# Attention's p turned by plain transposes with y divided by row sums at its end, a new table of planned positions, the relu experts in channel form, and norms moved to ScalarE

## The chip, the cores and the metric

The kernel runs on one core of a Trainium2 chip. The metric is the device time of one execution in microseconds, as the median of several runs. One more execution was recorded by the hardware profiler; the trace is of that one.

## The reference, cut to what matters

Four layers, each of a graph step and a dense step, over 16 graphs of 512 nodes with 128 channels. Every step is `x = x + step(layernorm(x))`.

```
layer 0: graph attention (softmax over adj), then a mamba2 block (chunks of 128)
layer 1: adj @ (x @ W) + b,                  then top-1 of 32 small experts
layer 2: conv over 17 taps + exp(-distance) message passing + GRU gates,
         then attention (4 heads, 2 kv heads) and top-2 of 8 swiglu experts
layer 3: layer_norm, adj @ h @ W_rel + b_rel + h @ W_root, relu,
         then top-2 of 16 relu experts and a last layer norm
```

The two places that the change computes in another way are these:

```
scores = jnp.where(causal, q @ k.T / sqrt(HD), -1e30)      # (head, t, s)
att = jax.nn.softmax(scores, axis=-1)
y = einsum('bhts,bhsd->bhtd', att, v)

h = relu(x @ w1[e] + b1[e]);  out = h @ w2[e] + b2[e]       # per chosen expert
y = x + sum of top_w * out
out = (y - mean) / sqrt(var + 1e-5) * gamma + beta
```

The attention is causal over the 512 nodes of each graph.

## The kernel before, in words

The program is a row of blocks; within each, the five engines run their own lists of instructions in order and meet at semaphores.

1. The **first phase** (`first_phase`) takes every graph through layers 0 to 2 up to the routing of the swiglu experts. A graph has six stages on each engine (`gat_*`, `mamba_*`, `gcn_*`, `top1_*`, `gru_*`, `attn_*`) and a tail (`tail_*`) that computes each token's two experts and scatters its row twice into a table in HBM (`moe_in`). Graph g uses buffer set `u = g % 2` (`work[u]`, the four PSUM banks `PS[u]`), so two graphs are under way: while one is in its attention, the next is in its mamba block. Each stage is a generator that yields between steps. The order in which an engine takes the steps of the graphs is set by a table of numbers, `START`, and a distance between graphs, `APART`: step k of graph g is sorted by `g * APART + START[k]`. The numbers only rank the steps; no engine waits for a time.
2. `table_phase` builds a table of jobs (a job is 128 rows of one expert), `swiglu_experts` runs 136 of them. GpSimd returns the result rows by an indirect DMA into `moe_back`.
3. The **second phase** (`second_phase`) does layer 3's graph step and the routing of its experts in four lanes of buffers (`lane_buffers`), with its own table `SECOND`.
4. `relu_experts` runs 144 jobs of layer 3's experts through the helper `experts_phase`, which it shares with the swiglu experts: turn the rows (L1932), first matmul with x as the stationary operand (L1939), turn the hidden rows (L1948), relu and bias on ScalarE (L2060), second matmul (L1955 bias, L1957), copy out on VectorE (L2009), indirect DMA on GpSimd (L1990).
5. The **last phase** (`last_phase`) adds the two returned rows of each token, and norms; its table is `LAST`.

**Attention before.** For each of four row tiles t: TensorE makes the scores (L1347) and adds the causal mask (L1349); VectorE takes the maxima (L1460); ScalarE makes exp and the row sums (L1409); VectorE takes the reciprocals of the sums (L1467); GpSimd writes a 128x128 identity scaled by the reciprocals, called `shares` (L1519); TensorE turns p by a matmul with it (L1356), which also divides by the row sums; VectorE and ScalarE copy half of it each out of PSUM (L1470, L1414); TensorE multiplies with v (L1365); VectorE copies y (L1473). Behind the last tile comes the output matmul (L1371).

**The second phase before.** VectorE applies both norms (`centred`, L1580). GpSimd computes the reciprocal roots (L1740 for two norms at once, L1744 for the third) and scatters each token's row for its first and its second expert (`k` of 0 and 1, four tiles each, L1284). The row's address is written into the same buffer (`addressed`, L1281), so the scatter for k = 1 first waits until that of k = 0 has landed.

**The last phase before.** VectorE does all but the reciprocal root: combine (L1586), statistics, `b.xh + beta` (L1769), centre (L1580), times gamma (L1775), add (L1777).

## Time and profile before

| what | value |
|---|---|
| three runs | 3628.41, 3647.77, 3601.84 us (median 3628.41) |
| profiled execution | 3599.84 us, span 3598.0 us |
| busy: TensorE, VectorE, ScalarE, GpSimd | 2773.6, 2024.9, 1310.9, 1215.8 us |
| first phase | 38 to 2537 us |
| swiglu experts | 2568 to 2897 us |
| second phase | 2897 to 3211 us |
| relu experts | 3247 to 3472 us |
| last phase | 3472 us to the end |

The borders of the stages are read from where the instructions of each begin and end. The stretches between them build the tables of jobs. "Busy" is the time in which an engine executes; an engine whose instructions are taken in order also loses the time in which its next one waits. The granted clock is a share of TensorE's full 2.4 GHz: 1.00 is 2.4 and 0.50 is 1.2 GHz, and a value between is a stretch with both. An fp32 matmul is two instructions in the trace, a transpose is one.

### The profile page before, as it was taken

The numbers are of one execution on the slowest core, as the hardware profiler recorded it, in microseconds if no ns is written. First come the engines' busy times: TensorE is split into PE (matmuls) and PEld (weight loads), VectorE is DVE, ScalarE is ACT, GpSimd is POOL, SyncE is SP. The second block draws the span as 40 slices with busy tenths as digits, with TensorE's granted clock in tenths as the row PEclk, the third lists the DMA queues.
The fourth block names the chain that finished last, engine by engine and source line by source line (L and its number), as shares of the span: only waits on it lengthen the run. The fifth ranks groups of instructions, "written<-read, shape, count | busy, mean of one in ns | idle before, by whom it ended". The sixth has DMA issues, their size and how long they took to land. (4 is left out here: it accounts for less than half of the span.)

```text
span 3598.0 us, 49395 instructions
## 1 busy us (share of the span) xinstructions
PE 2773.6 (77%) x15862; PEld 1927.0 (54%) x15862; DVE 2024.9 (56%) x6095; ACT 1310.9 (36%) x3394; POOL 1215.8 (34%) x1295
## 2 busy tenths in 40 slices
PE   2789788897888978889888798885499945629950
PEld 2456556565565655655556555553388833317740
DVE  4456555566555565565656656532355567744459
ACT  1244343443443334344344344332255511104520
POOL 3122323323233232332422324212244436645641
PEclk8789898898898989889789898887699977769975
DMA  3000101101010010000100100000322165433335
GB/s 100 12 12 1 36 1 36 34 3 36 1 36 34 2 36 3 34 34 2 36 4 33 34 2 33 16 6 10 98 59 58 45 189 158 127 104 90 86 99 165
DMA packets 198376, 171.25 MB, mean 48 GB/s; under 512 B 21496, under 2 KB 163787, under 8 KB 197484
## 3 DMA queue, kind: packets, MB, share of 16 engines
q1 hardware_dynamic: 180973, 134.38, 12.5%
q0 software_dynamic: 17152, 33.73, 2.8%
q8 instruction: 133, 2.18, 0.2%
q14 instruction: 118, 0.97, 0.1%
HBM read 115.84 MB, written 53.75 MB: 47 GB/s over the span
## 5 line engine op out<-in xcount | busy, mean ns | idle before, releaser
L1990 POOL DMA_INDIRECT moe_back<-work x280 | 275.1, 983 | 319.3 <-DVE work L2009 243.6
L1939 PE MATMUL PS<-experts,work 128*128 x832 | 271.8, 435 | 0.5 <-ACT work L2043 0.3
L484 POOL TENSOR_TENSOR rstd<-var,minus_half 128x4 f32<-128x4 f32 x96 | 97.1, 1011 | 497.1 <-DVE var L462 497.1
L1356 PE MATMUL PS<-work 128*128 128x128 f32 x1280 | 201.6, 323 | 63.3 <-POOL work L1519 63.3
L1356 PEld LDWEIGHTS PS<-work 128*128 128x128 f32 x1280 | 185.2, 230 | 87.3 <-POOL work L1519 76.7
L1957 PE MATMUL PS<-experts,work 128*128 (+1 forms) x1392 | 211.1, 282 | 0.1
L1409 ACT ACTIVATE work<-PS,sm 128x128 f32<-128x128 f32 (+3 forms) x256 | 131.6, 526 | 209.0 <-DVE sm L1461 209.0
L1957 PEld LDWEIGHTS PS<-experts,work 128*128 128x128 f32 (+1 forms) x1392 | 177.5, 191 | 3.7 <-issue 0.6
L1519 POOL TENSOR_TENSOR work<-ident,sm 128x256 f32<-128x256 f32 x128 | 84.4, 659 | 235.7 <-DVE sm L1467 235.3
L1939 PEld LDWEIGHTS PS<-experts,work 128*128 128x128 f32 x832 | 137.6, 192 | 33.3 <-issue 3.0
L2024 DVE SCALAR_TENSOR_TENSOR work<-work,PS 128x341 f32<-128x341 f32 x136 | 69.6, 512 | 144.3 <-ACT work L2016 142.3
L1932 PE MATMUL PS<-ident,work 128*128 128x128 f32 x280 | 78.5, 281 | 92.6 <-DMA work<-moe_in 91.9
L1284 POOL DMA_INDIRECT moe_in<-sent,sent_to x128 | 136.2, 1064 | 38.3 <-issue 28.9
L1505 POOL TENSOR_TENSOR den<-den,minus_half 128x4 f32<-128x4 f32 x16 | 16.3, 1018 | 387.0 <-DVE den L1435 387.0
L624 POOL TENSOR_TENSOR work<-work,adjT 128x512 f32<-128x512 f32 x64 | 98.5, 1567 | 135.1 <-DVE work L579 135.1
L1284 POOL DMA_INDIRECT moe_in<-work,experts x128 | 127.9, 999 | 43.0 <-issue 29.8
L915 POOL TENSOR_TENSOR work<-work 128x509 f32<-128x509 f32 (+2 forms) x48 | 65.3, 1361 | 218.7 <-ACT work L747 216.2
L1014 PE MATMUL PS<-xT,e_w 128*128 128x512 f32 x192 | 134.8, 791 | 0.6 <-ACT work L1035 0.6
L1035 ACT ACTIVATE work<-PS,e_b 128x512 f32<-128x512 f32 x128 | 87.8, 687 | 122.5 <-PE PS L1015 122.5
L1024 PE MATMUL PS<-e_w,work 128*128 128x128 f32 x1024 | 131.3, 281 | 0.0
L1460 DVE TENSOR_REDUCE sm<-PS 128x2 f32<-128x256 f32 (+3 forms) x128 | 104.9, 820 | 42.4 <-PE PS L1349 42.4
L1948 PE MATMUL PS<-ident,work 128*128 128x128 f32 (+1 forms) x696 | 125.3, 278 | 1.5 <-DVE work L2009 1.4
(455 smaller groups left out, 7140.4 us busy)
## 6 DMA issues: line engine op xcount, KB each, us to landing
adjT<-in_adj_t_dram SPq DMA_DIRECT2D x24, 1024.0 KB, 8.2
work<-moe_in SPq DMA_DIRECT2D x280, 64.5 KB, 1.8
adjT<-in_adj_dram SPq DMA_DIRECT2D x16, 1024.0 KB
work<-moe_back SPq DMA_DIRECT2D x64, 256.0 KB, 4.2
experts<-in_adj_t_dram SPq DMA_DIRECT2D x8, 1024.0 KB, 8.4
moe_back<-work POOLq DMA_INDIRECT x280, 2.3
carry_x<-x SPq DMA_DIRECT2D x16, 256.0 KB, 2.3
carry_x<-experts SPq DMA_DIRECT2D x16, 256.0 KB, 2.3
```

Of the source, the lines that this page charges most:

```text
L484: nc.gpsimd.tensor_tensor(rstd[u][:], var[u][:], minus_half[:], ALU.pow).then_inc(S[f"rstd{u}"], 1)
L624: nc.gpsimd.tensor_tensor(e, e, adjT[u][:, it, :], ALU.add).then_inc(S["gat_masked"], 1)
L1014: nc.tensor.matmul(PS[u][:, b, :], e1_w1[:, q, :], xT[u][:], start=True, stop=False)
L1024: mm = nc.tensor.matmul(PS[u][:, 1, cols(t)], work[u][:, q, cols(t)], e1_w2[:, q, :], start=False, stop=(q == G1 - 1))
L1284: nc.gpsimd.indirect_dma_start(out=moe_in, out_offset=bass.IndirectOffsetOnAxis(ap=to[:, t, k:k + 1], axis=0), in_=rows[:, t, :], in_offse ...
L1356: mm = nc.tensor.matmul(PS[u][:, h, cols(s)], work[u][:, 7 + h, cols(s)], shares(u)[:, h, :], start=True, stop=True)
L1409: ins = nc.scalar.activation(work[u][:, 7 + h, 0:w], PS[u][:, h, 0:w], ACT.Exp, scale=HDA ** -0.5, bias=sm[u][:, 1 + t, h:h + 1], accum_ou ...
L1460: ch.link(nc.vector.tensor_reduce(sm[u][:, 5, pair], PS[u][:, pair, 0:w], AX.X, ALU.max))
L1939: mm = nc.tensor.matmul(PS[j % 2][:, 1 + b, 0:hidden], chan_at(j), w(expert[j]), start=True, stop=True)
L1948: mm = nc.tensor.transpose(PS[j % 2][0:w, 3, cols(f)], work[j % 2][:, 8 + (j // 2) % 2, P * f:P * f + w], ident[:])
L1957: mm = nc.tensor.matmul(PS[j % 2][:, 3, 3 * P:4 * P], work[j % 2][0:w, 10 + (j // 2) % 2, cols(f)], down(expert[j], f, w), start=(f == 0 a ...
L1990: nc.gpsimd.indirect_dma_start(out=moe_back, out_offset=bass.IndirectOffsetOnAxis(ap=rows_in_at(j)[:, P:ROW].bitcast(I32), axis=0), in_=ro ...
```

## The change

- **Attention.** p is turned by a plain transpose with the identity (L1357 of the new kernel), so GpSimd's `shares` and the eight reciprocals per graph go. y stays undivided. Behind the last row tile, one reciprocal of all 16 row sums is taken, 16 small matmuls turn it (L1372), and VectorE multiplies y by it (L1484) before the output matmul (now L1378).
- **Tables.** `START`, `APART`, `SECOND`, `SECOND_APART`, `LAST` and `LAST_APART` have new numbers.
- **Second phase.** ScalarE applies both norms as `scale * x + bias`; VectorE computes the biases (`shifts`, `shift`).
- **Relu experts.** They have a phase of their own. The weights become the stationary operand, copied by VectorE into a fixed place (L2161), and the hidden values come out with channels on the partitions, so nothing is turned behind the first matmul. The copy of x goes from ScalarE to VectorE (L2166); relu and bias read PSUM on ScalarE.
- **Last phase.** ScalarE centres; GpSimd adds beta and multiplies by gamma.
- **First phase, GpSimd.** One `yield` fewer in `gat_gpsimd`.

```diff
-                    pe.wait_ge(S["a_shares"], by_pair(g, t, q))
+                    pe.wait_ge(S["a_p"], by_pair(g, t, q))
                     for h in (2 * q, 2 * q + 1):
                         for s in range(t + 1):
-                            mm = nc.tensor.matmul(PS[u][:, h, cols(s)], work[u][:, 7 + h, cols(s)], shares(u)[:, h, :],
-                                                  start=True, stop=True)
+                            mm = nc.tensor.transpose(PS[u][:, h, cols(s)], work[u][:, 7 + h, cols(s)], ident[:])
                     mm.then_inc(S["a_p_turned"], 1)
                 yield
                 pe.wait_ge(S["a_pT_dve"], at(g, t, T))
...
                 mm.then_inc(S["a_pv"], 1)
+            yield
+            pe.wait_ge(S["a_recip"], at(g))
+            for t in range(T):
+                for h in range(NHA):
+                    mm = nc.tensor.matmul(PS[u][HDA * h:HDA * (h + 1), 2, cols(t)],
+                                          recip_at(u)[:, t, h:h + 1].to_broadcast([P, HDA]), ident[:], start=True, stop=True)
+            mm.then_inc(S["a_recip_turned"], 1)
...
-                    pair = slice(2 * q, 2 * q + 2)
-                    yield
-                    dve.wait_ge(S["a_p"], by_pair(g, t, q))
-                    nc.vector.reciprocal(sm[u][:, 6, pair], sm[u][:, 1 + t, 4 + 2 * q:6 + 2 * q]).then_inc(S["a_recip"], 1)
                 yield
                 dve.wait_ge(S["a_p_turned"], by_pair(g, t, 0))
                 nc.vector.tensor_copy(turned_heads(u, 0, t), turned_ps(u, 0, t)).then_inc(S["a_pT_dve"], 1)
-                yield
-                dve.wait_ge(S["a_pv"], at(g, t, T))
-                nc.vector.tensor_copy(work[u][:, 5, cols(t)], PS[u][:, 0, 0:P]).then_inc(S["a_y"], 1)
+                if t < T - 1:
+                    yield
+                    dve.wait_ge(S["a_pv"], at(g, t, T))
+                    nc.vector.tensor_copy(work[u][:, 5, cols(t)], PS[u][:, 0, 0:P]).then_inc(S["a_y"], 1)
+            yield
+            dve.wait_ge(S["a_p"], by_pair(g, T - 1, 1))
+            nc.vector.reciprocal(recip_at(u), sm[u][:, 1:1 + T, 4:4 + NHA]).then_inc(S["a_recip"], 1)
+            yield
+            dve.wait_ge(S["a_pv"], at(g, T - 1, T))
+            ch.link(nc.vector.tensor_copy(work[u][:, 5, cols(T - 1)], PS[u][:, 0, 0:P]))
+            dve.wait_ge(S["a_recip_turned"], at(g))
+            nc.vector.tensor_tensor(work[u][:, 5, :], work[u][:, 5, :], PS[u][:, 2, :], ALU.mult).then_inc(S["a_y"], 1)
             yield
             dve.wait_ge(S["a_out"], at(g))
...
-                for q in PAIRS:
-                    yield
-                    if t > 0:
-                        pool.wait_ge(S["a_p_turned"], by_pair(g, t - 1, q))
-                    pool.wait_ge(S["a_recip"], by_pair(g, t, q))
-                    nc.gpsimd.tensor_tensor(shares(u, q), ident[:].unsqueeze(1).to_broadcast([P, 2, P]),
-                                            sm[u][:, 6, 2 * q:2 * q + 2].unsqueeze(2).to_broadcast([P, 2, P]), ALU.mult)\
-                        .then_inc(S["a_shares"], 1)
 
         def tail_gpsimd(pool, ch, g):
...
                 act.wait_ge(S["r_base"], g - LANES + 1)
-            for t in range(T):
-                ins = nc.scalar.activation(b.xh[:, t, :], b.x[:, t, :], ACT.Identity, bias=b.shift[:, t:t + 1],
+                act.wait_ge(S["r_sum"], g - LANES + 1)
+            for t in range(T):
+                ins = nc.scalar.activation(b.h[:, t, :], b.x[:, t, :], ACT.Identity, bias=b.shifts[:, 1, t:t + 1],
+                                           scale=b.rstd[:, 1, t:t + 1])
+            ins.then_inc(S["r_norm"], 1)
+            yield
+            for t in range(T):
...
             nc.scalar.activation(b.sum, b.bank[:, 1, :], ACT.Copy).then_inc(S["r_sum_sb"], 1)
+            yield
+            act.wait_ge(S["e3_shift"], g + 1)
+            if g >= LANES:
+                act.wait_ge(S[f"scattered{g % LANES}"], 16 * 2 * T * (g // LANES))
+                act.wait_ge(S[f"h_out{g % LANES}"], 16 * (g // LANES))
+            for t in range(T):
+                ins = nc.scalar.activation(b.sent[:, t, 0:P], b.x[:, t, :], ACT.Identity, bias=b.shift[:, t:t + 1],
+                                           scale=b.rstd[:, 0, t:t + 1])
...
             dve.wait_ge(S["r_rstd"], g + 1)
-            for t in range(T):
-                m = ch.mark(centred(b.h, b, 1, t))
-            nc.vector.scalar_tensor_tensor(out=b.shift, in0=b.mv[:, :, 0], scalar=-1.0, in1=b.rstd[:, 0, :],
+            nc.vector.scalar_tensor_tensor(out=b.shifts, in0=b.rstd, scalar=-1.0, in1=b.mv[:, :, 0].unsqueeze(1).to_broadcast([P, 2, T]),
                                            op0=ALU.mult, op1=ALU.mult).then_inc(S["r_shift"], 1)
-            ch.wait(m)
+            yield
+            dve.wait_ge(S["r_norm"], g + 1)
...
-            if g >= LANES:
-                dve.wait_ge(S[f"scattered{lane}"], 16 * 2 * T * (g // LANES))
-                dve.wait_ge(S[f"h_out{lane}"], 16 * (g // LANES))
-            for t in range(T):
-                ins = centred(b.sent[:, :, 0:P], b, 0, t)
-            ins.then_inc(S["sent"], 1)
+            nc.vector.scalar_tensor_tensor(out=b.shift, in0=b.mv[:, :, 0], scalar=-1.0, in1=b.rstd[:, 0, :],
+                                           op0=ALU.mult, op1=ALU.mult).then_inc(S["e3_shift"], 1)
...
-                dve.wait_ge(S["weights_in"], 32)
-            nc.vector.tensor_tensor(b.xh, b.xh, e3_beta.unsqueeze(1).to_broadcast([P, T, P]), ALU.add).then_inc(S["l_base"], 1)
-            yield
             dve.wait_ge(S["l_rstd"], g + 1)
-            for t in range(T):
-                m = ch.mark(centred(b.h, b, 0, t))
-            ch.wait(m)
-            ch.link(nc.vector.tensor_tensor(b.h, b.h, e3_gamma.unsqueeze(1).to_broadcast([P, T, P]), ALU.mult))
+            nc.vector.scalar_tensor_tensor(out=b.shift, in0=b.mv[:, :, 0], scalar=-1.0, in1=b.rstd[:, 0, :],
+                                           op0=ALU.mult, op1=ALU.mult).then_inc(S["l_shift"], 1)
+            yield
+            dve.wait_ge(S["l_scaled"], g + 1)
             dve.wait_ge(S["l_base"], g + 1)
             nc.vector.tensor_tensor(b.xh, b.xh, b.h, ALU.add).then_inc(S["l_x"], 1)
 
+        def last_scalar(act, b, g):
+            yield
+            act.wait_ge(S["l_shift"], g + 1)
+            if g >= LANES:
+                act.wait_ge(S["l_x"], g - LANES + 1)
+            for t in range(T):
+                ins = nc.scalar.activation(b.h[:, t, :], b.x[:, t, :], ACT.Identity, bias=b.shift[:, t:t + 1],
+                                           scale=b.rstd[:, 0, t:t + 1])
+            ins.then_inc(S["l_norm"], 1)
+
         def last_gpsimd(pool, ch, b, g):
+            yield
+            pool.wait_ge(S[f"x_in{g % LANES}"], 16 * of_four(g))
+            if g == 0:
+                pool.wait_ge(S["weights_in"], 32)
+            nc.gpsimd.tensor_tensor(b.xh, b.xh, e3_beta.unsqueeze(1).to_broadcast([P, T, P]), ALU.add).then_inc(S["l_base"], 1)
             yield
             pool.wait_ge(S["l_var"], g + 1)
             nc.gpsimd.tensor_tensor(b.rstd[:, 0, :], b.var[:, 0, :], minus_half[:], ALU.pow).then_inc(S["l_rstd"], 1)
+            yield
+            pool.wait_ge(S["l_norm"], g + 1)
+            nc.gpsimd.tensor_tensor(b.h, b.h, e3_gamma.unsqueeze(1).to_broadcast([P, T, P]), ALU.mult).then_inc(S["l_scaled"], 1)
...
+                            nc.tensor.transpose(PS[j % 2][:, 0, 0:P], rows_in_at(j)[:, 0:P], ident[:]).then_inc(S["t_x"], 1)
...
+                            for f in range(2):
+                                mm = nc.tensor.matmul(PS[j % 2][:, 1, cols(f)], weights_at(j)[:, cols(f)], chan_at(j), start=True, stop=True)
+                            mm.then_inc(S["t_up"], 1)
...
+                            nc.tensor.matmul(PS[j % 2][:, 3, 0:P], ones_h[0:PARTS, :],
+                                             e3_b2[:, bass.ds(e, 1), :].rearrange("p o c -> p (o c)"), start=True, stop=False)
+                            for f in range(2):
+                                mm = nc.tensor.matmul(PS[j % 2][:, 3, 0:P], hidden_at(j, f),
+                                                      e3_w2[:, bass.ds(e, 1), f, :].rearrange("m o c -> m (o c)"),
+                                                      start=False, stop=(f == 1))
+                            mm.then_inc(S["t_out"], 1)
...
+                            for f in range(2):
+                                ins = nc.scalar.activation(hidden_at(j, f), PS[j % 2][:, 1, cols(f)], ACT.Relu,
+                                                           bias=e3_b1[:, bass.ds(e, 1), f])
+                            ins.then_inc(S["t_hidden"], 1)
...
+                            nc.vector.tensor_copy(weights_at(j), e3_w1[:, bass.ds(e, 1), :, :].rearrange("c o f m -> c (o f m)"))\
+                                .then_inc(S["t_weights"], 1)
+                            dve.wait_ge(S["t_x"], j + 1)
...
+                            nc.vector.tensor_copy(chan_at(j), PS[j % 2][:, 0, 0:P]).then_inc(S["t_x_chan"], 1)
...
+                            nc.vector.tensor_copy(rows_out_at(j), PS[j % 2][:, 3, 0:P]).then_inc(S["t_out_sb"], 1)
...
-        APART = 1751
+        APART = 1365
...
         SECOND = {
-            "gpsimd": [133, 454, 675, 711, 758, 794],
...
+            "gpsimd": [268, 472, 764, 836, 957, 992],
         }
-        SECOND_APART = 175
+        SECOND_APART = 204
...
         LAST = {
-            "vector": [0, 94, 163],
-            "gpsimd": [44],
+            "scalar": [98],
+            "vector": [0, 96, 150],
+            "gpsimd": [23, 44, 114],
         }
-        LAST_APART = 79
+        LAST_APART = 52
```

The names in the rows below: `PS` is PSUM, `work` the big SBUF buffer, `ident` the identity, `adjT` the adjacency, `moe_in` the table of routed rows. First, TensorE in the first phase, at the end of one graph's attention. Before (L722 and L729 are the next graph's mamba block, L953 to L959 its gcn stage):

```order
L1349 MATMUL PS<-causal,ident_h 128x128 x4
L722 MATMUL PS<-ident,work 128x128 x4
L729 MATMUL PS<-m_wol,work 128x128 x8
L1356 MATMUL PS<-work 128x128 x16
L953 MATMUL PS<-adjT,experts 128x512 x4
L1365 MATMUL PS<-work 32x128 x16
L958 MATMUL PS<-bias_parts,ones_h 128x128
L959 MATMUL PS<-gcn_w,work 128x128
...
L1371 MATMUL PS<-a_o,work 128x128 x4
```

The same place now (L724 and L731 are mamba, L955 is gcn, L1357 turns p, L1372 turns the reciprocals, L1378 is the output matmul):

```order
L1350 MATMUL PS<-causal,ident_h 128x128 x4
L724 MATMUL PS<-ident,work 128x128 x8
L731 MATMUL PS<-m_wol,work 128x128 x8
L1357 MATMUL PS<-ident,work 128x128 x16
L1365 MATMUL PS<-work 32x128 x16
L1372 MATMUL PS<-ident,sm 32x128 x16
L1378 MATMUL PS<-a_o,work 128x128 x4
...
L955 MATMUL PS<-adjT,experts 128x512 x4
```

The gcn matmuls stood between the turning of p and the matmul with v, and now stand behind the output matmul; the small matmuls of the reciprocals are new. Further up in the same graph, the turning of the GRU's new state (L1125, now L1127) stood behind the first four of the 16 pairs of mask rows (L682, L684) and now stands behind all of them.

Second, GpSimd in the steady part of the second phase. L1281 (now L1283) writes the addresses at the start of a scatter, L1284 (now L1286) scatters one tile, L1744 and L1740 (now L1756 and L1752) are the powers. Before:

```order
L1744 TENSOR_TENSOR experts<-experts,minus_half 128x4
L1740 TENSOR_TENSOR experts<-experts,minus_half 128x8
L1281 IOTA work 128x4
L1284 DMA moe_in<-work,experts 133248x129 x4
L1281 IOTA work 128x4
L1284 DMA moe_in<-work,experts 133248x129 x4
```

Now:

```order
L1756 TENSOR_TENSOR experts<-experts,minus_half 128x4
L1752 TENSOR_TENSOR experts<-experts,minus_half 128x8
L1283 IOTA work 128x4
L1286 DMA moe_in<-work,experts 133248x129 x2
L1283 IOTA work 128x4
L1286 DMA moe_in<-work,experts 133248x129 x6
```

The two powers stood behind both scatters of a graph. Now they stand behind the first scatter of one graph, and the second scatter of that graph (the next L1283 with two tiles) comes after them, mixed with the first scatter of the graph that follows.

Third, TensorE in one job of the relu experts. Before:

```order
L1932 MATMUL PS<-ident,work 128x128
L1939 ISA
L1939 MATMUL PS<-experts,work 128x256
L1948 MATMUL PS<-ident,work 128x128 x2
L1955 ISA
L1955 MATMUL PS<-bias_parts,ones_h 128x128
L1957 ISA
L1957 MATMUL PS<-experts,work 128x128
```

Now:

```order
L2113 MATMUL PS<-ident,work 128x128
L2121 MATMUL PS<-work 128x128 x2
L2129 ISA
L2129 MATMUL PS<-bias_parts,ones_h 128x128
L2132 ISA
L2132 MATMUL PS<-experts,work 128x128
```

One matmul of 256 columns and two transposes have become two matmuls of 128 columns. (ISA is the instruction that computes an address.)

## Rows read from the trace of the kernel before

**Rows 1.** The page's first line.

```profile
span 3598.0 us, 49395 instructions
```

**Rows 2.** Busy time per stage: window, length, engines, granted clock, DMA share, GB/s.

```profile
38.00:2537.00 2499.00, 2063.75 (x11584) 1394.68 (x11584) 1390.89 (x3856) 960.72 (x2288) 727.14 (x767) 0.87 0.06 21
...
2897.00:3211.00 314.00, 171.71 (x928) 110.58 (x928) 215.33 (x1088) 58.26 (x128) 174.39 (x192) 0.74 0.47 145
...
3247.00:3472.00 225.00, 220.49 (x1429) 168.23 (x1427) 102.36 (x286) 118.64 (x429) 141.50 (x144) 0.99 0.28 79
3472.00:3598.00 126.00, 0.00 (x0) 0.00 (x0) 105.98 (x384) 0.00 (x0) 16.93 (x16) 0.50 0.61 168
```

**Rows 3.** One line's instructions (L1384, once per graph): min/median/max ns, first and last start.

```profile
L1384 PE MATMUL PS<-e_router,work x128: 256/256/382, 302.2 to 2521.5; 128*128 128x8 f32 x128
```

**Rows 4.** Groups by line: count, busy us, mean ns, idle before, releaser.

```profile
L1356 PE MATMUL PS<-work 128*128 128x128 f32 x1280 | 201.6, 323 | 63.3 <-POOL work L1519 63.3
...
L1519 POOL TENSOR_TENSOR work<-ident,sm 128x256 f32<-128x256 f32 x128 | 84.4, 659 | 235.7 <-DVE sm L1467 235.3
...
L1365 PE MATMUL PS<-work 128*32 128x128 f32 x1280 | 52.3, 292 | 38.6 <-ACT work L1414 38.6
...
L531 PE MATMUL PS<-ident,work 128*128 128x128 f32 x256 | 35.2, 284 | 7.6 <-ACT work L559 5.2 <-DVE work L589 2.4
```

**Rows 5.** TensorE's waits, 38 to 2537 us: total, times, longest.

```profile
PE PS L1356 <- POOL work L1519: 63.3, 57, 4.0
PE PS L1125 <- DVE work L1207: 61.8, 16, 5.7
PE PS L1365 <- ACT work L1414: 38.6, 49, 1.2
```

**Rows 6.** Timeline of TensorE in one attention: start, us, engine, line.

```profile
1289.11 2.24 PE L1356 MATMUL PS<-work 128*128 128x128 f32 x8 [1.23 <-POOL work L1519]
...
1310.01 2.94 PE L1356 MATMUL PS<-work 128*128 128x128 f32 x24 [1.62 <-POOL work L1519]
```

**Rows 7.** Busy time in the stretch of one attention, as in rows 2.

```profile
1260.00:1335.00 75.00, 57.32 (x390) 41.23 (x388) 46.22 (x119) 27.55 (x83) 26.55 (x31) 0.82 0.12 41
```

**Rows 8.** GpSimd's lines in the second phase; the first row is L1281's wait.

```profile
  DMA moe_in<-work,experts: 59.7, 16
...
L1740 POOL TENSOR_TENSOR experts<-experts,minus_half x16: 1625/1626/1669, 2901.7 to 3154.5; 128x8 f32<-128x8 f32 x16
...
L1744 POOL TENSOR_TENSOR experts<-experts,minus_half x16: 1008/1043/1380, 2921.4 to 3185.4; 128x4 f32<-128x4 f32 x16
...
L1284 POOL DMA_INDIRECT moe_in<-work,experts x128: 957/962/1650, 2938.8 to 3210.6; - x128
```

**Rows 9.** Timeline of the relu experts (TensorE, GpSimd), then VectorE's copies by line.

```profile
3343.16 0.60 PE L1939 MATMUL PS<-experts,work 128*128 x2
...
3344.00 0.66 PE L1957 MATMUL PS<-experts,work 128*128 x4
3344.49 0.27 PE L1932 MATMUL PS<-ident,work 128*128 128x128 f32 x1
3344.60 0.38 PE L1939 MATMUL PS<-experts,work 128*128 x1
...
3470.30 0.98 POOL L1990 DMA_INDIRECT moe_back<-work  x1 [0.31 <-issue]
...
L2054 DVE COPY work<-PS 128x256 f32<-128x256 f32 x144 | 61.2, 425 | 55.0 <-PE PS L1939 54.9
...
L423 DVE COPY gat_wdst<-gat_wa 128x128 f32<-128x128 f32 x1 | 0.2, 227 | 0.0
```

**Rows 10.** VectorE's timeline in the last phase; GpSimd's add with a repeated operand.

```profile
3592.06 1.11 DVE L1580 TENSOR_SCALAR work<-experts 128x128 f32<-128x128 f32 x4
3593.20 0.69 DVE L1775 TENSOR_TENSOR work<-work 128x512 f32<-128x512 f32 x1
...
L921 POOL TENSOR_TENSOR experts<-experts,m_blin x8: 1730/1734/1742, 355.2 to 2282.8; 128x512 f32<-128x512 f32 x8
```

166 lines of the change are left out of this document (112 added, 54 removed), and 39 rows, old and new, of the table START.

## The prediction

> **What bounds the kernel now.** I read the table of stages first [rows 2]. The program is a row of separate blocks, and five of them hold nearly all of the span of 3598.0 us [rows 1]: the first phase from 38 to 2537 us, the swiglu experts to 2897, the second phase to 3211, the relu experts from 3247 to 3472, and the last phase to the end. Each has its own limit, so the shares of the whole page say little.
>
> In the first phase TensorE is busy 2063.75 of 2499 us. One graph follows another every (2521.5 - 302.2) / 15 = 147.95 us [rows 3]. TensorE is in the chain nearly all the time and works through its rows in order, so a wait of TensorE there is lost for good. The largest waits are L1356 for GpSimd's L1519 (63.3 us) and L1125 for VectorE's L1207 (61.8 us); the third is L1365 for ScalarE's copy (38.6 us) [rows 5]. In the stretch of one attention TensorE is busy 57.32 of 75 us at a granted clock of 0.82 [rows 7]: part of it runs at 1.2 GHz. Eight matmuls of L1356 took 2.24 us there, and 24 of them 2.94 us at 2.4 GHz [rows 6], so 0.28 against 0.12 us each, the first with some overhang in it.
>
> In the second phase no engine is full by its busy time: VectorE 215.33 and GpSimd 174.39 of 314 us [rows 2]. But GpSimd also waits 59.7 us for its own scatters to land (L1281) [rows 8]. Busy plus that is 234 us, and ahead of an indirect DMA of GpSimd stands a gap of 0.31 us even where nothing holds it [rows 9]; for 128 of them that is some 38 us. Together 272 us, or 17.0 us for each of the 16 graphs, and the period is (3154.5 - 2901.7) / 15 = 16.85 us [rows 8]. GpSimd sets the pace. In the relu experts TensorE is full (220.49 of 225 us) at clock 0.99 for 144 jobs [rows 2], 1.53 us each. In the last phase VectorE is busy 105.98 of 126 us, 6.6 us per graph [rows 2], and the start of that stage is the wait for its first loads.
>
> **The first phase.** Removed: L1356 turned p by a matmul with a scaled identity, two instructions for each tile (1280 for 640 tiles), 201.6 us busy [rows 4]. A plain transpose is one instruction. The nearest row is L531, which turns the attention tiles of the first graph layer: 35.2 us for 256, so 0.1375 us each. 640 of them are 88 us: a gain of 114 us. Added: 16 small matmuls per graph (L1372) that turn the reciprocals, 512 instructions of 32 columns of weights; the nearest row is L1365, 52.3 us for 1280, so 0.041 us each: 21 us. The wait of 63.3 us for GpSimd goes. The link that falls away is one VectorE reciprocal and L1519 with a mean of 659 ns [rows 4], with two hand-overs about 1 us; 57 waits had a mean of 1.1 us, so nearly all of it goes, and what is late next is ScalarE's exp, which is there 1 us sooner. Bounds for this term: 40 to 63 us.
>
> Two things cost. At the end of a graph y is now multiplied by the turned reciprocals before L1378 may start. A 128x512 VectorE operation took 0.69 us [rows 10], with the hand-over 1.0 us, 16 us in all; behind it on VectorE is queued the neighbour's norm, for which L955 waits. And the new table puts the neighbour's L955 behind L1378, where before L953 stood between L1356 and L1365 of the last tile row and covered ScalarE's copy; that cover is gone and about 1.2 us per graph comes out, 19 us. The table gives something back: L1127 (formerly L1125) now stands behind all sixteen pairs of mask rows instead of the first four. I count 15 of its 61.8 us, since the rows ahead of it wait for ScalarE themselves; bounds 0 to 50. The rest of the order of TensorE is nearly the same, so I give the table nothing more. Sum: -114 + 21 - 63 + 16 + 19 - 15 = -136 us, or 8.5 us per graph, and a period of 139.5 us.
>
> The granted clock can move this either way. I keep its share as it is. GpSimd loses 84 us of work, which it has no need of: it waits for long stretches in this phase.
>
> **The second phase.** Two norms move from VectorE to ScalarE: eight operations of 1.11 / 4 = 0.28 us [rows 10] per graph, 2.2 us, less one small one. ScalarE has room (58.26 of 314 us [rows 2]). This would not move GpSimd's pace. The table does: before, the two powers stand behind the second scatter of a graph, and the wait for the landing of the first is bare; now they stand between the two scatters. They are 1.63 and 1.04 us long (L1740 and L1744) [rows 8], so 2.67 us per graph can lie inside a wait of 59.7 / 16 = 3.7 us. GpSimd's period falls from 17.0 to 14.4 us. VectorE is then at 215.33 / 16 - 2.1 = 11.4 us. It gets a new wait: for ScalarE's norm of the same graph (VectorE itself takes 1.1 us for the same four operations [rows 10]; with ScalarE's slower start and two hand-overs I put 2 us) between the shift that it computes and the gamma multiplication, and nothing of another graph stands between the two; behind it are queued the routing steps of older graphs, for which GpSimd's scatters wait. 13.4 us, close behind GpSimd. I take 15.0 us: -30 us. Bounds: -40 if all of it counts, 0 if VectorE's new wait sets the pace.
>
> **The relu experts.** Before, a job on TensorE is 1.44 us from one L1939 to the next: 0.84 us for the first matmul of 256 columns, two turns and the bias, 0.49 us for the four instructions of 128 columns of L1957, and 0.11 us for the transpose of the rows [rows 9]. Now it is the transpose, four instructions of 128 columns for the first weights (0.49), the bias (under 0.1) and the four as before: 1.15 to 1.2 us. GpSimd is close: its indirect DMA of 0.98 us with 0.31 us ahead of it is 1.29 us [rows 9]. VectorE now has three copies per job and a register load every four jobs. The copy of the weights has no row of its shape; it lies between the 0.227 us of L423 (half the columns) and the 0.425 us of L2054, whose source is PSUM [rows 9]; I take 0.3. From the end of one job's last matmul, VectorE must copy the output, the next weights and the next x before TensorE can start the next job's first matmul: 0.29 + 0.3 + 0.29 and three hand-overs of some 0.15, 1.3 us, of which 0.1 lies under the transpose. I take 1.40 us per job: 144 x 0.13 = -19 us. Bounds 1.29 (-35) and 1.60 (+10).
>
> A rule speaks against this copy. In the second phase GpSimd's 128 scatters took 0.96 to 1.65 us with VectorE at work beside them, and the middle one 0.96 [rows 8], so a lock was rare there. The Trainium skill, SBUF: State Buffer, section SBUF: two separate sides, says that a VectorE fp32 copy between SBUF tiles locks GpSimd out, so that it can't write the descriptors of its DMA; by the rows the scaled sum is 3420 us, by the page 3450 us (rival 4), and the trace of before has no such copy to tell by.
>
> **The last phase.** VectorE loses per graph the centring (1.11), the gamma multiplication and the beta addition (0.69 each) [rows 10] and gains a small one: from 6.6 to 4.3 us. GpSimd gets the two wide ones. The nearest row is L921, 1.73 us for the same shape with a repeated operand [rows 10], so 3.5 us, and a power of 1.0 as L1744 [rows 8]: 4.5 us, with hand-overs 4.8. The DMA engines are busy 0.61 of 126 us [rows 2], 4.8 us for each graph. Three resources within 0.5 us of each other, and SP issues in order. I take 5.2 us: 16 x 1.4 = -22 us, bounds -30 and -8.
>
> **The sum** goes against the profiled execution, 3599.84 us (span 3598.0 and 1.8 us around it): 3600 - 136 - 30 - 19 - 22 = 3393 us. That execution lies 0.8% under the median of the three runs, 3628.41 us, and below all of them. The measurement will be a median again, so I scale by 3628.41 / 3599.84: 3420 us.
>
> **Rivals.** (1) The clock falls for good in the attention stretch. TensorE has less to do there than before, and that stretch already runs at 0.82 [rows 7]. A clock of 0.82 is 48 of 75 us at 2.4 GHz, in which TensorE works 57.32 / 75 of the time, 37 us, and 30 us after the change. All of it at 1.2 GHz would take up to 1.3 times as long again [rows 6], and less where a matmul is long; I take 25 us per graph, 400 us in all: 3393 + 400, scaled 3823 us, slower. It decides from 13 us per graph (207 / 16), half of that. Against it: the relu experts, a third of whose instructions are transposes, run at a clock of 0.99 [rows 2]. Chance 0.04. The Trainium skill, TensorE: Matmul & The Clock Gate, Part 4: PE-mode transpose, says that the full clock does not engage for transposes; by that rule this rival would be the likely one and the time 3823 us, and the clock of 0.99 in the relu experts speaks against it.
>
> (2) New waits eat most of the first phase's gain: ScalarE's exps and copies are late wherever GpSimd was, and the multiplication at the end and the uncovered copy cost double. Then the gain there is 40 to 70 us, and the time is 3393 + 80 = 3473, scaled 3501 us. For it: 38.6 us of waits for copies exist already [rows 5]. Chance 0.16.
>
> (3) The table does more than the rows that I compared show, and with fewer bare waits the clock stays up: a period of 135 us, another 72 us: 3321, scaled 3347 us. For it: waits and the low clock stand in the same stretch [rows 7]. Chance 0.16.
>
> (4) The copy lock costs in the relu experts: GpSimd's DMA of 1.29 us grows by the copy of 0.2 to 0.4 us to 1.5 to 1.7 us, the stage gains nothing or loses 20 us: 3393 + 30, scaled 3450 us. Chance 0.12; it lies inside the range. By the page of the skill named above this is the case that must come.
>
> (5) The change does nothing that counts, because one stage gains and another loses as much: 3600 to 3650 us. Chance 0.04.
>
> **The numbers.** The forecast proper, with each stage within its bounds, holds 0.48. The measurement tells some 2% from no change. Faster by over 2% means under 3556 us: forecast, (3), (4) and nearly all of (2), 0.92. Within 2%: 0.04. Slower: 0.04. The range takes in (3), (4) and the middle of (2): 3330 to 3510 us.
>
> **What the new profile would show.** L1357, which turns p, at 640 instructions and 80 to 95 us busy; no GpSimd row among TensorE's waits in attention; the tail's router matmuls (now L1391) 139 to 140 us apart from graph to graph; GpSimd's landing wait in the second phase near 1 us per graph and a period of 15 us; relu jobs at 1.4 us, with VectorE or GpSimd full to nine tenths; a last phase of about 5.2 us per graph with the DMA engines over 0.85. I am wrong if the granted clock of the first phase leaves 0.87 by more than 0.03, or if ScalarE's exp appears among TensorE's waits with over 40 us.

## The result, and the profile after

The changed kernel takes 3532.97 us (median of 10 runs, 3525.85 to 3541.33), the kernel before 3607.74 us beside it (10 runs, 3598.92 to 3647.77): ratio 0.977, 95% interval 0.974 to 0.981. Forecast were 3420 us with a range of 3330 to 3510. The sign was right, the size was not: 75 us came in the place of 208. The profiled execution's span was 68.9 us shorter than that of before. The kernel before itself ran at anything from 3599 to 3652 us, at a mean granted clock of 0.860 down to 0.846, so a time or a ratio counts only against the kernel before as it ran in the same group of runs.

The page's first line, the same windows as in [rows 2] (window, length, busy time of TensorE, its weight loads, VectorE, ScalarE, GpSimd, then granted clock, DMA share, GB/s), the two lines that mark the periods, and marks of the borders between stages:

```profile
span 3529.1 us, 48772 instructions
```

```profile
38.00:2510.00 2472.00, 2003.93 (x11456) 1303.45 (x11456) 1378.45 (x3760) 959.32 (x2288) 643.29 (x639) 0.86 0.06 21
...
2868.00:3178.00 310.00, 157.59 (x928) 108.67 (x928) 186.57 (x976) 106.02 (x256) 169.77 (x189) 0.76 0.49 148
...
3213.00:3407.00 194.00, 174.37 (x1440) 163.87 (x1440) 107.41 (x431) 90.13 (x288) 142.63 (x144) 0.95 0.34 95
3407.00:3529.00 122.00, 0.00 (x0) 0.00 (x0) 97.97 (x304) 26.37 (x64) 65.26 (x48) 0.50 0.63 173
```

```profile
L1391 PE MATMUL PS<-e_router,work x128: 175/256/382, 295.5 to 2495.0; 128*128 128x8 f32 x128
```

```profile
L1752 POOL TENSOR_TENSOR experts<-experts,minus_half x16: 1623/1624/1668, 2875.2 to 3135.8; 128x8 f32<-128x8 f32 x16
```

```profile
3187.86 0.20 POOL L1832 MEMSET work<- 128x128 f32 x1 [5.17 <-DMA moe_in<-work,experts]
...
3405.63 0.98 POOL L1947 DMA_INDIRECT moe_back<-work  x1 [0.30 <-issue]
```

The first phase's period went from 147.95 us [rows 3] to (2495.0 - 295.5) / 15 = 146.63 us, the second phase's from 16.85 [rows 8] to (3135.8 - 2875.2) / 15 = 17.37 us. Cut at the first power of the second phase, at the first write of the table of jobs behind it (3187.86; before 3216.83) and at the last return DMA (3405.63; before 3470.30), the gain is:

| stretch | forecast | measured |
|---|---|---|
| first phase and swiglu experts | -136 | -26.5 |
| second phase | -30 | -2.5 |
| table and relu experts | -19 | -35.7 |
| last phase | -22 | -4.2 |

TensorE's waits in the first phase now, as in [rows 5] (total, times, longest):

```profile
PE PS L691 <- DVE work L870: 59.4, 16, 3.7
PE PS L1365 <- ACT work L1421: 45.0, 49, 1.2
PE PS L1328 <- ACT work L496: 34.4, 16, 2.2
...
PE PS L1365 <- DVE work L1472: 22.1, 15, 1.6
...
PE PS L1357 <- ACT work L1416: 18.5, 42, 3.0
...
PE PS L1127 <- DVE work L1209: 7.6, 7, 5.7
```

GpSimd is gone from the list, as foretold, and L1127's wait fell by 54 us. But L691, which multiplies the mamba states and hardly waited before, waits 59.4 us in its place, and the idle time of TensorE in the stage rose from 2499 - 2063.75 = 435 us [rows 2] to 2472 - 2003.93 = 468 us. VectorE's multiplication at the end of attention costs TensorE 13.9 us at L1378, near the forecast's 16:

```profile
PE PS L1378 <- DVE work L1484: 13.9, 16, 0.9
```

GpSimd's waits in the second phase, now and (the row by itself) before:

```profile
POOL experts L1756 <- DVE experts L1708: 56.5, 16, 18.5
...
POOL work L1283 <- DVE experts L1747: 20.1, 13, 5.1
...
POOL work L1283 <- DMA moe_in<-work,experts: 16.1, 11, 2.2
```

```profile
POOL experts L1744 <- DVE experts L1692: 27.7, 5, 12.4
```

The groups that changed (count, busy us, mean ns, idle before):

```profile
L1357 PE MATMUL PS<-ident,work 128*128 128x128 f32 x640 | 103.5, 307 | 20.6 <-ACT work L1416 18.5
...
L1588 DVE SCALAR_TENSOR_TENSOR experts<-work,weight_of,experts 128x128 f32<-128x128 f32 x128 | 51.4, 462 | 0.6
...
L1516 POOL TENSOR_TENSOR den<-den,minus_half 128x4 f32<-128x4 f32 x16 | 31.2, 1951 | 261.3 <-DVE den L1442 261.3
L1453 DVE SCALAR_TENSOR_TENSOR var<-mv,rstd 128x4 f32<-128x4 f32 x16 | 28.0, 1752 | 0.0
...
L1756 POOL TENSOR_TENSOR experts<-experts,minus_half 128x4 f32<-128x4 f32 x16 | 16.6, 1036 | 56.5 <-DVE experts L1708 56.5
```

Three of them tell of something the forecast had not: L1453 works on 4 columns and takes 1752 ns in the mean, L1516 takes 1951 ns, and the combine L1588 takes 462 ns. The same three operations before:

```profile
L1446 DVE SCALAR_TENSOR_TENSOR var<-mv,rstd x16: 154/155/158, 230.8 to 2455.6; 128x4 f32<-128x4 f32 x16
```

```profile
L1505 POOL TENSOR_TENSOR den<-den,minus_half 128x4 f32<-128x4 f32 x16 | 16.3, 1018 | 387.0 <-DVE den L1435 387.0
```

```profile
L1586 DVE SCALAR_TENSOR_TENSOR experts<-work,weight_of,experts 128x128 f32<-128x128 f32 x128 | 36.4, 347 | 0.6
```

The timeline shows what stands beside L1453: GpSimd's wide L927, and both end together.

```profile
1262.23 1.93 POOL L927 TENSOR_TENSOR work<-work,m_d 128x1024 f32<-128x1024 f32 x1
```

```profile
1262.34 1.85 DVE L1453 SCALAR_TENSOR_TENSOR var<-mv,rstd 128x4 f32<-128x4 f32 x1
```

### The profile page after: what moved, and what is told of

The parts are those of the page before. It is cut to its first block and busy times, and to the rows that moved or that the text cites. A ratio compares the mean times of both kernels' runs of the same rounds, so it can differ in the third digit from the quotient of the medians.

```text
span 3529.1 us, 48772 instructions
## 1 busy us (share of the span) xinstructions
PE 2650.2 (75%) x15734; PEld 1826.8 (52%) x15734; DVE 1980.9 (56%) x5951; ACT 1354.1 (38%) x3442; POOL 1180.1 (33%) x1199
## 5 line engine op out<-in xcount | busy, mean ns | idle before, releaser
L1947 POOL DMA_INDIRECT moe_back<-work x280 | 276.2, 987 | 282.2 <-DVE work L2043 201.6
L1981 PE MATMUL PS<-experts,work 128*128 x544 | 181.7, 457 | 0.0
L1286 POOL DMA_INDIRECT moe_in<-sent,sent_to x128 | 131.5, 1027 | 39.0 <-issue 25.4
L2148 ACT ACTIVATE work<-PS,e_b 128x128 f32<-128x128 f32 x288 | 90.1, 363 | 134.9 <-PE PS L2121 133.0
L1286 POOL DMA_INDIRECT moe_in<-work,experts x128 | 126.9, 992 | 41.3 <-issue 29.3
L626 POOL TENSOR_TENSOR work<-work,adjT 128x512 f32<-128x512 f32 x64 | 82.7, 1308 | 162.6 <-DVE work L579 162.3
L947 POOL TENSOR_TENSOR den<-den,minus_half 128x4 f32<-128x4 f32 x16 | 16.2, 1014 | 350.7 <-DVE den L899 350.7
L1026 PEld LDWEIGHTS PS<-e_w,work 128*128 128x128 f32 x1024 | 119.1, 191 | 7.7
L1357 PE MATMUL PS<-ident,work 128*128 128x128 f32 x640 | 103.5, 307 | 20.6 <-ACT work L1416 18.5
L1516 POOL TENSOR_TENSOR den<-den,minus_half 128x4 f32<-128x4 f32 x16 | 31.2, 1951 | 261.3 <-DVE den L1442 261.3
L1328 PE MATMUL PS<-work,a_qk 128*128 128x512 f32 x128 | 88.9, 859 | 34.4 <-ACT work L496 34.4
L1999 PE MATMUL PS<-experts,work 128*128 (+1 forms) x816 | 113.4, 275 | 0.1
L1981 PEld LDWEIGHTS PS<-experts,work 128*128 128x128 f32 x544 | 93.9, 192 | 28.4 <-issue 1.7
L2050 ACT ACTIVATE work<-PS 128x341 f32<-128x341 f32 x136 | 62.1, 457 | 110.2 <-PE PS L1981 110.2
```

The lines of the kernel that those rows point to most:

```text
L1026: mm = nc.tensor.matmul(PS[u][:, 1, cols(t)], work[u][:, q, cols(t)], e1_w2[:, q, :], start=False, stop=(q == G1 - 1))
L1286: nc.gpsimd.indirect_dma_start(out=moe_in, out_offset=bass.IndirectOffsetOnAxis(ap=to[:, t, k:k + 1], axis=0), in_=rows[:, t, :], in_offse ...
L1328: mm = nc.tensor.matmul(PS[u][:, i, :], a_qk[:, i, :], work[u][:, 1, :], start=True, stop=True)
L1357: mm = nc.tensor.transpose(PS[u][:, h, cols(s)], work[u][:, 7 + h, cols(s)], ident[:])
L1947: nc.gpsimd.indirect_dma_start(out=moe_back, out_offset=bass.IndirectOffsetOnAxis(ap=rows_in_at(j)[:, P:ROW].bitcast(I32), axis=0), in_=ro ...
L1981: mm = nc.tensor.matmul(PS[j % 2][:, 1 + b, 0:hidden], chan_at(j), w(expert[j]), start=True, stop=True)
```

## The experiments

**A table of the first phase**, one row for each kernel whose first phase differs. "1.2 GHz" is TensorE's time per graph at the lower clock, from the granted clock c in 15 windows per graph of width w over 14 graphs (sum of 2(1 - c)w); "idle" is the period less TensorE's busy time.

| kernel | period | 1.2 GHz | idle |
|---|---|---|---|
| before, four traces (its own, e3, e4, e17) | 147.95, 150.19, 150.69, 151.15 | 32.4, 37.2, 38.2, 39.2 | 21.4 to 21.6 |
| changed, three traces (its own, e2, e5) | 146.6 | 34.8 to 35.5 | 23.7 to 23.9 |
| e1 attention alone | 149.00 | 40.8 | 23.7 |
| e6 L927 behind L1453 | 146.21 | 37.3 | 22.3 |
| e7 fillers | 147.31 | 27.5 | 20.1 |
| e8 L870 earlier too | 146.42 | 37.4 | 22.4 |
| e9 p turned by matmul | 146.59 | 24.0 | 23.6 |
| e10 no division | 148.13 | 40.5 | 23.9 |
| e11 three fillers | 147.69 | 32.6 | 21.5 |
| e12 transposes twice | 148.36 | 29.0 | 23.5 |
| e13, e16 combined, matmul | 145.62, 145.23 | 25.9, 24.6 | 21.6 |
| e14 other turns by matmul | 148.51 | 19.0 | 22.2 |
| e15 combined, transposes | 145.97 | 37.1 | 22.2 |

The four traces of before's first phase are of one code. TensorE's idle time is the same in them to 0.2 us per graph (the wait that differs most, L1356's, has 58.1 to 63.3 us in all), and what differs is the clock. They give an estimate of its price: (151.15 - 147.95) / (39.2 - 32.4) = 0.47 us for each us at 1.2 GHz. It is used below for other kernels too, where it stays an estimate.

**e1 to e4: the stages one by one.** Each is the kernel before with one part of the change. For e1, in short (START's numbers stay, the entries of the steps that are gone are taken out):

```diff
-  vector step list of START: 4 x [max, recip, recip, pT, y], out
+  4 x [max, pT, y], recip and multiply ahead of out; other numbers as before
```

> The kernel before with the new attention alone: p turned by 640 plain transposes, one reciprocal, the 16 small matmuls and the multiplication at the end. START keeps its old numbers: the entries of GpSimd's shares and of seven small VectorE steps are taken out, and the two new steps of the end stand right ahead of the output matmul. Theory A (the instructions saved come out in full, and the new table spoils it: it takes covers away and puts the wait of L691 in the place of that of L1127): this kernel gains more than the first phase of the changed kernel did (26.5 us), 60 to 110 us, ratio 0.970 to 0.983, and L1127's wait of about 60 us is still there. Theory B (the granted clock takes the gain back: attention is slack with less to do, and more of the work around it runs at 1.2 GHz): it gains 0 to 30 us, ratio 0.992 to 1.000, and TensorE's clock in the first phase falls from 0.87 to 0.85 or less. Theory C (TensorE waits for the next engine wherever it waited for GpSimd): it gains 0 to 40 us with L1357's and L1365's waits for ScalarE together over 90 us and the clock unchanged.

> The kernel before with the first phase of the changed kernel: the new attention, the new START and APART and GpSimd's one yield fewer; the other stages as before. If stages add up, it is 26 to 29 us under before, ratio 0.992 to 0.993, as the traces of before and after show for that stretch. Theory A: it is slower than the kernel with the new attention and the old order. Theory B: it is as fast as that one within 15 us. A rival in which the order is a gain by itself: it is faster than that one by over 15 us.

> The kernel before with the relu experts of the changed kernel alone (144 jobs, weights stationary, values in channel form). If stages add up, 35 us under before, ratio 0.990, with the return DMAs of GpSimd (L1947 in the changed kernel) 1.29 us apart: the DMA of 0.98 us and 0.31 us ahead of it. The rival, the copy lock: the DMAs grow beside the copy of the weights and the period is 1.4 us or more.

> The kernel before with the second phase of the changed kernel: ScalarE's norms and the new SECOND. The traces gave 2.4 us less for this stretch with a period that went from 16.85 to 17.4 us. If it is additive, the ratio is 0.998 to 1.001. Theory D: GpSimd now reaches its powers before VectorE has their input (L1756 waits for L1708) and its second route scatter before VectorE has its rows (L1747): two waits for VectorE in the place of the one for the landing, and the second phase is bound by the round trip through GpSimd, VectorE and ScalarE. Theory E: VectorE's wait for ScalarE's norm (27.4 us) alone sets the pace.

Measured, with before at 3647.02 us: e1 0.994 (0.992 to 0.996), e2 0.981 (0.979 to 0.984), e3 0.992 (0.989 to 0.994), e4 1.000 (0.998 to 1.001). Attention with the old order gains 22 us. With the new table it is 69 us, 47 more, so theory A, that the table spoils it, is refuted. Theory B's numbers came (0 to 30 us, a clock of 0.85 in the first phase), and theory C's did not: L1357's and L1365's counterparts wait 45.2 us for ScalarE together and not over 90, though the idle time did rise (23.7 us per graph against 21.4 to 21.6). e1 and e2 have the same idle time; what differs is the clock, 40.8 against 35.5 us at 1.2 GHz. At 0.47 that is worth 2.5 us, as much as the 2.4 us between their periods. Why the new order has the better clock stays open. e2 was expected to gain 26 to 29 us and gained 69, because before ran at a lower clock (0.847 to 0.853) in this group than in its own first trace (0.860). In e1 GpSimd's 63.3 us went, and VectorE's norm of the neighbour took 53.6 in front of the gcn matmuls (18.2 before):

```profile
PE PS L1125 <- DVE work L1207: 61.8, 16, 5.7
PE PS L953 <- DVE xh L477: 27.7, 8, 5.1
PE PS L953 <- DVE experts L477: 25.9, 8, 3.2
```

In e3 the return DMAs are 1.29 us apart, as in the changed kernel. There is no copy lock to be seen: GpSimd's return DMA in the relu experts had a median of 982 ns before and 983 ns beside the new copies, and its longest was 1103 ns.

**e5 to e7: the waits, one edit per stage.** e5 is the changed kernel again. e6 and e7, against it:

```diff
e6, first phase, GpSimd, ahead of L927
+            if g > 0:
+                pool.wait_ge(S["a_shift"], at(g - 1))
e6, SECOND
-            "gpsimd": [268, 472, 764, 836, 957, 992],
+            "gpsimd": [267, 472, 764, 836, 957, 992],
e6, last phase: both wide GpSimd operations to last_vector (gamma's shown)
-            nc.gpsimd.tensor_tensor(b.h, b.h, e3_gamma..., ALU.mult).then_inc(S["l_scaled"], 1)
+            nc.vector.tensor_tensor(b.h, b.h, e3_gamma..., ALU.mult)
e7, first phase, TensorE, ahead of the wait of L691 (shorter ones ahead of L684 and L1328)
+            for _ in range(4 if g > 0 else 0):
+                filler(u, 1, 0, N)        # matmul of ident and a_cos, never read
e7, SECOND
+            vector 445 -> 490, gpsimd 268 -> 267 and 472 -> 500
```

> The changed kernel once more, unedited, as the measure for the runs beside it. Waits of the engines are taken to be the same as in its first trace (TensorE's L691 59.4 us, L1328 34.4 us); only the granted clock may differ. The period of a graph in the first phase is 146.6 us if the clock is near 0.86 there, and 0.5 us longer for each 1 us more per graph at 1.2 GHz.

> The changed kernel with one edit in each of three stages; each is read from its own stage. First phase: GpSimd's wide multiplication L927 waits until VectorE has done the small L1453. Theory, the two engines shut each other out while one of them works SBUF to SBUF: L1453 falls from 1752 ns to about 160, ScalarE's norm and TensorE's L1328 come 1.6 us sooner, the wait of L1328 falls from 34.4 to about 10 us and the period from 146.6 to 145 to 145.5 us. Rival, L1453 waits for something else: it stays at 1.7 us. Second phase: SECOND's first entry of GpSimd 267 in the place of 268, so that L1752 of graph g+1 stands ahead of L1756 of graph g, with which it is tied now. Theory, the period of 17.1 us is the loop L1752, norm on ScalarE, TensorE, L1708, L1756, L1752: without the tie it falls to 16.5 us or less. Rival, the loop runs through VectorE's order too: under 0.3 us. Last phase: VectorE adds beta and multiplies by gamma again, GpSimd has only the power. Theory of the shut-out: L1588 falls from 460 to 347 ns, eight of them from 4.32 to 2.31 us, and the period from 6.43 to 5.8 us, 9 us in all, though VectorE has more to do. Rival, VectorE's own work is the bound and the combines are slowed by the DMA: it rises to 7 us.

> The changed kernel with extra matmuls whose results nobody reads, put where TensorE waits: 384 columns ahead of the third and 256 ahead of the fourth group of mask rows (L684), four times 512 columns ahead of L691, 512 ahead of L1328. At 2.4 GHz they take 0.43 us per 256 columns of fp32 twice over, some 5.4 us per graph, and fit in the waits of 7.4 us. Theory of the clock: the low clock of 17 us that begins at these waits is put off or gone, time at 1.2 GHz falls from 35 to 20 to 28 us per graph, and the first phase is 3 to 7 us per graph shorter. Rival, the clock doesn't follow this idleness: the low clock stays at 35 us and the fillers cost 0 to 3 us per graph. Second phase: as in the other kernel with the powers swapped, and VectorE's L1704 behind the shifts of the graph that follows (445 becomes 490), GpSimd's L1756 at 500. Theory of the loop: the period falls under 16 us. Rival: VectorE's or GpSimd's own queue is next at 17 us.

Against before at 3627.58 us: e5 0.974 (0.967 to 0.981; 3529.37 us), e6 0.971 (0.964 to 0.978; 3516.00), e7 0.971 (0.965 to 0.978; 3523.39). The three intervals overlap, so the totals do not tell the kernels apart; the stages, read from one trace each, do.

*Last phase*: from the last return DMA to the end 112.5 us in e6, against 123.3 in e5. That the two engines shut each other out is shown: with GpSimd's wide operations gone, VectorE does two more operations of 0.69 us and is still faster. The changed kernel's VectorE, then e6's (L1590 is the same combine; the row that follows each is 6.4 and 5.9 us behind):

```profile
3456.37 4.32 DVE L1588 SCALAR_TENSOR_TENSOR experts<-work,weight_of,experts 128x128 f32<-128x128 f32 x8
...
3462.81 4.32 DVE L1588 SCALAR_TENSOR_TENSOR experts<-work,weight_of,experts 128x128 f32<-128x128 f32 x8
```

```profile
3455.65 0.69 DVE L1789 TENSOR_TENSOR work<-work 128x512 f32<-128x512 f32 x1
...
3456.99 2.31 DVE L1590 SCALAR_TENSOR_TENSOR x<-work,weight_of,x 128x128 f32<-128x128 f32 x8
...
3462.85 0.34 DVE L1590 SCALAR_TENSOR_TENSOR experts<-work,weight_of,experts 128x128 f32<-128x128 f32 x1
```

*First phase*: L1453 (L1455 in e6) falls to a median of 156 ns (row below) and L1328's wait from 34.4 to 12.9 us, both as the theory has it. The period falls by 0.4 us only: the idle time fell by 1.6 us per graph, and TensorE was 2.5 us longer at 1.2 GHz (e6's four executions have a clock of 0.836 to 0.847, the changed kernel's 0.847 to 0.854). The Trainium skill, SBUF: State Buffer, section SBUF: two separate sides, says that VectorE and GpSimd share one pair of ports by an exclusive lock, held for a whole instruction, where VectorE has two SBUF inputs and GpSimd's operation reads SBUF; L1453, L1516 and L1588 above agree. The same page's trap for copies, on which rival 4 drew, is not borne out by the DMAs of the relu experts.

```profile
L1455 DVE SCALAR_TENSOR_TENSOR var<-mv,rstd x16: 151/156/160, 231.5 to 2427.4; 128x4 f32<-128x4 f32 x16
```

*Second phase*: from its first power to the table 312.7 us in e5, 309.2 in e6, 301.2 in e7 (period 17.37, 16.92, 16.37). In the changed kernel GpSimd waits 38 us behind the first graph (56.5 less the first wait of 18.5) for VectorE's L1708 in front of the power L1756, with L1752 of the next graph behind it; VectorE then waits 27.4 us for ScalarE's norm. The loop, as I read it, is L1752, shifts, norm, turn, sums, L1708, L1756, L1752 of the next graph, and the two powers are tied in SECOND (268 + 204 = 472). Untying it on GpSimd alone gave 0.45 us per graph; with VectorE's L1704 and GpSimd's L1756 placed later as well it was 1.0 us in all, so the order on GpSimd was not the only tie. e7 moved those two entries together, and which of them did it is not shown. e4 had shown this stage by itself at 312.2 us, as in the changed kernel.

*Fillers*: L691's wait falls to 8.1 us and the time at 1.2 GHz falls by 7.3 us, worth 3.4 at the price above; the period is 0.7 us longer all the same, so the fillers cost 4.1. The time at 1.2 GHz does fall when TensorE's waits are filled, and it doesn't pay.

**e8 to e11.** e8 joins e6 with L870 ahead of the attention statistics (1313 to 1290) and a third SECOND (routing at 712, 770, 775). The others against the changed kernel:

```diff
e9
-  mm = nc.tensor.transpose(PS[u][:, h, cols(s)], work[u][:, 7 + h, cols(s)], ident[:])
+  mm = nc.tensor.matmul(PS[u][:, h, cols(s)], work[u][:, 7 + h, cols(s)], ident[:], start=True, stop=True)
e10 (y is not divided by the row sums)
-  16 matmuls of recip_at(u) per graph, and work[u][:, 5, :] times PS[u][:, 2, :]
e11
+            for _ in range(3 if g > 0 else 0):
+                filler(u, 1, 0, N)
```

> The changed kernel with what paid so far, and two more moves of the tables. First phase: GpSimd's L927 waits for VectorE's L1453, and VectorE's L870 stands ahead of the statistics of the attention norm (1313 becomes 1290 in START), so that TensorE's L691 can start about 1 us sooner: its wait falls from 59.4 to 45 us; by the waits the period is 145 to 145.5 us, and by the clock (more time at 1.2 GHz when the waits move) it stays at 146.2 us. Second phase: powers swapped, L1704 at 490, the routing steps 26 to 32 later (712, 770, 775; TensorE and ScalarE 735; GpSimd 30 later), so that VectorE doesn't wait for TensorE's logits (76.5 us in the kernel with the second table): if that wait sets the pace the period falls from 16.4 to 15 us; rival, GpSimd's scatters and powers are full at 16.4 us. Last phase: beta and gamma on VectorE, as measured, 11 us less than the changed kernel. In all 3480 to 3500 us where the changed kernel has 3529.

> The changed kernel with p turned by matmuls with the identity in the place of transposes: 1280 instructions in the place of 640, all else as it is. It tells what the transposes are worth by themselves. By the prediction's step (201.6 us against 88) it is 114 us slower. Theory W, the instructions count at 2.4 GHz, 0.12 against 0.12 to 0.14 us each, and part of them lies inside waits of the chain scores, exp, turn, copy: 30 to 70 us slower. Theory of the clock, a transpose counts as little work and lowers the clock: with matmuls the time at 1.2 GHz falls from 35 to under 30 us per graph, and it is slower by under 30 us or not at all.

> The changed kernel without the division by the row sums: the 16 small matmuls of a graph (L1372) and the multiplication of y (L1484) are left out, the reciprocal stays, so y is not normalised. The prediction put the two at 21 and 16 us. If the steps at the end of attention are on the path as they stand it is 30 to 45 us faster than the changed kernel; if TensorE then waits for what follows (L955's norm) it is under 20 us.

> The changed kernel with three extra matmuls of 512 columns ahead of TensorE's wait at L691 and no others (2.6 us at 2.4 GHz, 5.2 us at 1.2 GHz, in a wait of 3.7 us). Theory of the clock: time at 1.2 GHz falls by 3 us or more per graph, the period stays within 0.5 us of 146.6. Rival: the clock is as before (34.8 us per graph) and the fillers, which run at 1.2 GHz here, cost 1 to 1.5 us per graph.

Against before at 3648.99 us: e8 0.981 (0.973 to 0.988), e9 0.975 (0.968 to 0.982), e10 0.975 (0.968 to 0.983), e11 0.978 (0.970 to 0.985); the changed kernel had 0.977 and 0.974, and none of these is told from it by its total. That is the surprise. e9 issues 640 instructions more than the changed kernel, and the period of its trace is the same. e10 leaves out 37 us of work by the forecast's terms and gains nothing; its trace even has a period 1.5 us longer, with the same idle time. The traced executions are not the middle ones, though: e9's, 3530.07 us, is the fastest of four with a median of 3542.89, and e10's, 3553.42 us, is one of 3538.12 to 3557.62. So e9 may cost 10 to 14 us against the changed kernel (3532.97 and 3529.37 us), and that e10 is slower is not shown, only that it is not faster. The mean clock is higher in every execution of e9 (0.870 to 0.877) than in any of the changed kernel (0.847 to 0.854), and in e10 (0.839 to 0.847) it is at most as high. In the traces, turned by matmul, TensorE was 24.0 us at 1.2 GHz in the place of 34.8; without the small matmuls, 40.5. The 14 graphs in one window, for the changed kernel, e9 and e10 (the third number from the right is the granted clock):

```profile
295.00:2348.00 2053.00, 1718.71 (x9998) 1116.42 (x9998) 1195.30 (x3263) 837.59 (x2000) 561.09 (x557) 0.88 0.07 22
```

```profile
293.00:2345.00 2052.00, 1721.53 (x10559) 1147.80 (x10558) 1200.23 (x3271) 836.73 (x2000) 561.77 (x558) 0.92 0.07 22
```

```profile
292.00:2366.00 2074.00, 1739.89 (x9533) 1110.79 (x9532) 1189.85 (x3246) 838.31 (x2000) 560.46 (x557) 0.86 0.07 21
```

e8 missed in the second phase (352 us): GpSimd waited 65.1 us for L1749 (the routed rows, that came later) and VectorE 73.5 us for the power behind it, a new loop. Its L691 waited 43.6 us as expected. The period was 146.42 us, near the 146.2 of the clock theory, but not by the clock: the time at 1.2 GHz was that of e6 (37.4 and 37.3 us) and so was the idle time (22.4 and 22.3 us), as the wait had moved, 12.8 us of it to L488 and 6.9 us to the wait for ScalarE that was L1328's. e11 lost 1.1 us per graph, as its rival said, with 2.2 us less at 1.2 GHz.

**e12 to e14: the kind of instruction, or how busy TensorE is.** e12 issues each transpose twice; e13 is the changed kernel with e9's matmuls, e6's first and last phase and e7's SECOND; e14 is e13 with L488, L656, L724 and L1127 as matmuls too.

```diff
e12
+  for _ in range(2):
       mm = nc.tensor.transpose(PS[u][:, h, cols(s)], work[u][:, 7 + h, cols(s)], ident[:])
```

> The changed kernel with each transpose of p issued twice into the same place: 1280 transposes, as many instructions and about as much TensorE time as the 1280 matmuls of the kernel that turned p by matmul (168.1 us busy, period 146.6 us, 24 us per graph at 1.2 GHz). Theory K, what counts for the granted clock is the kind of instruction (a transpose does not keep the clock up, a matmul does): time at 1.2 GHz stays at 35 us per graph or more, and the period is 148.5 to 152 us. Rival B, what counts is that TensorE is busy: the time at 1.2 GHz falls to 24 to 28 us as with the matmuls and the period is 146 to 147.5 us.

> The changed kernel with what paid in its own stage: p turned by matmul, GpSimd's L927 behind VectorE's L1453, SECOND with the powers swapped and L1704 at 490 (stage 11.4 us shorter where it ran before), beta and gamma of the last phase on VectorE (10.8 us shorter). First phase by theory K: 146.6 us less up to 1.3 us of the wait that goes, 145.3 to 146.6 us. In all 3486 to 3508 us on a run of the changed kernel's kind (3529).

> The same kernel with the other transposes of the mamba, gru and norm steps (L488, L656, L724, L1127: 36 per graph) as matmuls too, two instructions for each. Theory K: time at 1.2 GHz falls again, by 3 to 10 us per graph, and the period is 0 to 3 us shorter than in the kernel beside it. Rival: these stand where TensorE waits for data anyway; the low clock there stays and the period grows by up to 3.5 us, the instructions added.

Against before at 3648.10 us: e12 0.975 (0.974 to 0.977), e13 0.956 (0.954 to 0.958; 3488.17 us), e14 0.972 (0.971 to 0.974). The groups of p's turning in e9 (L1357) and e12 (L1358):

```profile
L1357 PE MATMUL PS<-ident,work 128*128 128x128 f32 x1280 | 168.1, 287 | 22.8 <-ACT work L1416 20.2
```

```profile
L1358 PE MATMUL PS<-ident,work 128*128 128x128 f32 x1280 | 162.4, 282 | 18.4 <-ACT work L1417 15.1
```

e12's window of 14 graphs, beside e9's above:

```profile
290.00:2367.00 2077.00, 1748.06 (x10559) 1150.41 (x10557) 1194.63 (x3275) 838.81 (x2001) 564.30 (x559) 0.90 0.07 21
```

The same count, nearly the same busy time of these groups, the same idle time (23.5 and 23.6 us), but 29.0 against 24.0 us at 1.2 GHz and a period 1.8 us longer. Neither theory holds alone: keeping TensorE busier with transposes brought 34.8 down to 29.0, and matmuls in their place 5.0 more. The executions bear this out: 0.864 to 0.868 in e12, between the changed kernel's 0.847 to 0.854 and e9's 0.870 to 0.877. The Trainium skill, TensorE: Matmul & The Clock Gate, Part 4: PE-mode transpose, says that transpose mode "doesn't count as PE-busy the same way"; the 24.0 against 29.0 us at equal counts agree. e14 has the least time at 1.2 GHz of all, 19.0 us, and loses to e13: 6.9 us less is worth 3.2, and the period is 2.9 us longer, so the added instructions cost 6.1 by that price.

**e15 to e17: the combined kernels side by side.** e15 is e13 with transposes, e16 is e13 again, e17 is e15 with the first phase of before.

> The combined kernel (GpSimd's L927 behind L1453, the second table with L1704 at 490, the last phase on VectorE) with p turned by transposes as in the changed kernel: the measure for the one that turns it by matmul, on the same chip. Theory K, transposes bring the clock down and matmuls do not: this one has 35 to 38 us per graph at 1.2 GHz against 26, and the two are within 0.5% of each other although this one has 640 instructions less. Rival, the two differ by what the instructions take (4 us per graph): this one is 1.5 to 2% faster.

> The combined kernel that turns p by matmul once more (3488 us before, ratio 0.956), beside the one with transposes: 3483 to 3505 us.

> The combined kernel with the first phase of the kernel before (shares on GpSimd, old START): what the new first phase is worth beside the rest. Stages add up: before less 30 for the relu experts, 14 for the second phase and 15 for the last phase, ratio 0.982 to 0.985; the kernel with the new first phase and the matmul turn is 1.5 to 2.8% faster than this one.

Against before at 3646.84 us: e15 0.963 (0.961 to 0.965; 3507.18 us), e16 0.957 (0.954 to 0.959; 3483.79 us), e17 0.981 (0.979 to 0.983). The kernel with 640 instructions more is the faster one, by 0.65% in the medians, and the intervals don't meet, though single executions do overlap (3476.19 to 3508.07 us against 3491.86 to 3521.93). The two lie a little further apart than theory K's 0.5%; its rival, that e15 is 1.5 to 2% faster, is refuted. The clocks do not overlap: 0.867 to 0.876 in e16, 0.834 to 0.847 in e15. The clock of e15 and e16 in the window of 14 graphs:

```profile
288.00:2332.00 2044.00, 1733.45 (x9998) 1128.51 (x9997) 1196.48 (x3270) 839.75 (x2000) 565.49 (x557) 0.87 0.07 22
```

```profile
290.00:2323.00 2033.00, 1730.67 (x10560) 1157.67 (x10558) 1196.98 (x3272) 840.73 (x2001) 567.22 (x559) 0.92 0.07 22
```

The new first phase is worth 1.8% (e17 to e15) here, more than the 27 us between the two first traces: there before had its good clock (32.4 us at 1.2 GHz), here 39.2. e16 is 4.3% faster than before; the changed kernel had 0.974 and 0.977, so e16 is some 2% faster than that too, compared through before.

## Why the prediction was wrong

**First phase, the failed steps.** The term was -93 us of instructions (-114 + 21), -43 of waits and covers, nothing for the clock. The first two traces have 33 us more of idle time, and 2.4 us more at 1.2 GHz per graph, 18 us in all at 0.47; what is left of -26.5 is -78 for the instructions. Of the miss of 109 us, 76 lie in the waits, 18 in the clock, 15 in the instructions. The clock's part depends on the trace of before: its other three have 37.2 to 39.2 us at 1.2 GHz, more than the changed kernel, and against them the phase gains 57 to 72 us (16 times the difference of the periods). The waits' part does not: the idle time is 2.3 to 2.5 us per graph longer against all four.

- *"57 waits had a mean of 1.1 us, so nearly all of it goes"*. This step failed most. The wait for GpSimd did go, and waits for what comes next grew: L1357 now waits 18.5 us for the exp, L1365 for the copies 67.1 us (38.6 before), L1328 34.4 (19.3 before; 12.9 in e6, where L1453 is kept apart from GpSimd). A link that leaves a chain saves only down to the next link, and e1, whose idle time rose as much, shows the same with the old order. The forecast's own rival 2 had this, at a gain of 40 to 70 us in the first phase and with a chance of 0.16.
- *"I count 15 of its 61.8 us"*, of the wait of L1127 that the table moved. It gave back 54, and L691, which moved up to just behind it, waited 56 more. I had followed the instruction that the table moved, and not the one that it left exposed.
- *"The granted clock can move this either way. I keep its share as it is."* The share over the whole stage hid the matter: 0.87 and 0.86. e9 gives the price. Against matmuls in the same place the transposes cost (34.8 - 24.0) x 0.47 = 5.1 us of clock per graph by that estimate, and as the periods of the two traces are equal, that is also what their fewer instructions save. By the medians of e9 and the changed kernel 0.6 to 0.9 us per graph may be left, 10 to 14 us of the forecast's 114. This does not contradict the -78 above, which is counted against before's L1356: those 1280 instructions took 201.6 us there, and 168.1 in e9 at the better clock. Rival 1 had the direction, at 400 us and with a chance of 0.04. Against it stood the relu experts' 0.99, where transposes lie between matmuls with hardly a wait; in attention they lie beside waits. That this is the difference is argued and not tested.
- *L1357 at "80 to 95 us busy"*: it took 103.5, which is the 15 us in the instructions. Its rate came from L531 [rows 4], which runs at a granted clock of 1.00, and L1357 has 0.86 in the mean over its stretches.

The forecast named two signs of being wrong, a clock that leaves 0.87 by more than 0.03 and an exp with over 40 us among TensorE's waits. Neither showed (0.86 and 18.5 us): the added waits lay elsewhere, at L691, L1365 and L1328, and a change of 2.4 us per graph at 1.2 GHz moves the stage's mean clock by only 0.01.

The division's instructions took 17.3 us (L1372, forecast 21) and its wait 13.9 (forecast 16), so both were sized well; but leaving them out in e10 saved nothing: the idle time stayed, and in the trace the time at 1.2 GHz grew.

**Second phase.** The power that I wanted inside the landing wait went there: that wait fell from 59.7 to 16.1 us. The step that failed is *"2.67 us per graph can lie inside a wait of 59.7 / 16 = 3.7 us"* as a gain: GpSimd now waits 76.6 us for VectorE (L1708 and L1747; 27.7 before) in its place. The lower bound, 0, was about right; VectorE's new wait for ScalarE (27.4 us) does not set the pace alone: it is 27.4 us in e6 too, whose period is 0.45 us shorter.

**Relu experts.** The term was mis-sized to the safe side: a job takes 1.29 us, set by GpSimd's DMA, which the text had as its bound, and not the 1.40 of VectorE's chain of three copies, which lay under it.

**Last phase.** *"from 6.6 to 4.3 us"* for VectorE failed: it is at 6.43, never idle, as its combines take 4.32 us in the place of 2.31 beside GpSimd's wide operations. Moving the two operations to GpSimd cost VectorE 2.0 of the 2.3 us that the change freed there.

## What to carry to other kernels

Price a removed wait by the next link of its chain, and when a table moves an instruction away from a wait, look for the one that is now first behind the late operand. Before moving an elementwise operation from VectorE to GpSimd, count what VectorE does meanwhile with two SBUF inputs: it may stand still as long. Work taken from TensorE in a stretch with waits can be paid back in a lower clock; compare the time at 1.2 GHz per period, not the mean, and try the plain matmul beside the transpose.

## What the runs showed of the hardware that was not expected

- Turning fp32 tiles by matmul with the identity, two instructions each, cost nothing clear of noise against transposes in the changed kernel (e9), and in the combined one it was faster, 0.957 against 0.963 of before (e16, e15). TensorE was 24.6 and not 37.1 us per graph at 1.2 GHz there.
- Leaving out 256 small matmuls (512 instructions) and 16 multiplications gained nothing: 40.5 us at 1.2 GHz against 34.8, at the same idle time.
- VectorE's 4-column operation took 1.75 us beside a GpSimd operation of 1.93 us, and GpSimd's power of 4 columns 1.95 us in the mean, where it stands beside VectorE's L870 (the pair below) and ends 0.9 us behind it. In both pairs the one that begins second waits for the other. A semaphore wait that keeps L1453 and L927 apart brings 1752 back to 156 ns.

```profile
1259.15 1.22 DVE L870 TENSOR_TENSOR work<-work,sm 128x1024 f32<-128x1024 f32 x1
```

```profile
1259.26 2.01 POOL L1516 TENSOR_TENSOR den<-den,minus_half 128x4 f32<-128x4 f32 x1 [14.40 <-DVE den L1442]
```

- One code ran its first phase in 147.95 to 151.15 us per graph with equal idle time, by the clock. Why it differs from run to run stays open; so does why the low clock sits where it does within a graph.
